# Feed-forward products of a vision tower: 192 features as 128 + 64, the 64s in opposite halves of the array

## The edit

In the feed-forward stage the features are split 128 and 64 in place of 96 and 96. Keys, values and four of the six up blocks become a matmul over 128 rows and a rest over 64; two rests, which use opposite row halves of the array (rows 0 to 63, rows 64 to 127) and write to different PSUM banks, are put side by side, and all eight rests of a step stand in one stretch. Up blocks 4 and 5 and the query keep two matmuls per product (a second one over 128 rows, half of them zero). Biases of keys and of the up blocks move from contraction rows into ScalarE's evictions, which become one instruction per half; those of the query go into VectorE's operation. The key sets lie 128 wide, which makes logits three matmuls in place of four. ScalarE's second gelu moves behind three copies. Each step also loads one more row per image, and the feed-forward stage's loads begin after its first preparations on VectorE.

In the tokenizer all six weight pieces are loaded ahead of the second input; attention's weights are loaded one per two items from item 18 on in place of all at once; the position tables go from item 34 to item 71 and the key sets from item 74, every second item, to item 83, two in three items.

```diff
-        weights(1)
-        weights(2)
-        load(1)
-        weights(3)
-        weights(4)
-        load(2)
-        weights(5)
+        for t in range(1, KT):
+            weights(t)
...
-    pool.wait_ge(w_ready, 1)
...
+        pool.wait_ge(tok_psum, 18 + 2 * n)
         pool.dma_start(dst, src).then_inc(aw_loaded, 16)
...
-    H_AT, T_AT, LN_AT, X_AT, K_AT = 32, 34, 46, 62, 74
+    H_AT, T_AT, LN_AT, X_AT, K_AT = 32, 71, 46, 62, 83
+    def first_keys(n):
+        j = -(-(n - K_AT) * 2 // 3)
+        return j if 0 <= j < JOBS and K_AT + 3 * j // 2 == n else None
...
+            sp.dma_start(urow[r][0:1], ranks_d[i, 3:4]).then_inc(f_slot[r], 16)
...
+        sp.wait_ge(row_ready, 6)
         for s in STEPS:
             if live(s + 2): load_c(s + 2, s % 2)
...
-            for t3, part in enumerate(((0,), (0, 1), (1,))):
+            for t3, f in enumerate((0, 0, 1)):
                 o = psum[0:QT, L0 if t3 < 2 else L1, (t3 % 2) * NT:(t3 % 2 + 1) * NT]
-                for k in part:
-                    h = HQ * (t3 - k)
-                    t = mm(o, qblk[:, k, h:h + HQ, :], kT[r][:, k], start=(k == part[0]), stop=(k == part[-1]))
+                t = mm(o, qblk[:, HQ * t3:HQ * (t3 + 1), :], kT[r][:, f], start=True, stop=True)
...
+        def c_up_full(i):
+            pe.wait_ge(c_n2T, i + 1)
+            after(pe, c_g[2], i)
+            after(pe, c_out, i)
+            for n in range(2):
+                for e in range(2):
+                    mm(up_out(n, e), W1[:, n, e], n2T[:, e], start=(n == 0), stop=False, skip_group_check=True)
+        def a_full(i, r):
+            pe.wait_ge(a_nT, i + 1)
+            after(pe, d_h, i - 1)
+            after(pe, b_cm, i - 1)
+            for f in range(2):
+                mm(k_out(f), Wk[:, f], nT[r][:, f], start=True, stop=False, skip_group_check=True)
+            for f in range(2):
+                mm(v_out(f), nT[r][:, f, f * TC:(f + 1) * TC], Wv[:, f], start=False, stop=False, skip_group_check=True)
+        def c_up_rest(i):
+            for n in range(2):
+                t0 = mm(up_out(n, 0), W1_rest[high, n], n2T[high, 1], start=False, stop=True, skip_group_check=True)
+                t1 = mm(up_out(n, 1), W1_rest[low, n], n2T[low, 0], start=False, stop=True, skip_group_check=True)
+            t0.then_inc(c_up[0], 1)
+            t1.then_inc(c_up[1], 1)
+        def a_rest(i, r):
+            mm(k_out(0), Wk_rest[high], nT[r][high, 1], start=False, stop=True, skip_group_check=True)
+            mm(k_out(1), Wk_rest[low], nT[r][low, 0], start=False, stop=True, skip_group_check=True)
+            mm(v_out(0), nT[r][high, 1, 0:TC], Wv_rest[high], start=False, stop=True, skip_group_check=True).then_inc(a_k_ps, 1)
+            mm(v_out(1), nT[r][low, 0, TC:NT], Wv_rest[low], start=False, stop=True, skip_group_check=True).then_inc(a_v_ps, 1)
...
-            if live(c): c_upward(c, 0)
-            if live(c): c_upward(c, 1)
-            if live(a): a_keys(a, r)
-            if live(a): a_values(a, r)
+            if live(c): c_up_full(c)
+            if live(a): a_full(a, r)
+            if live(c): c_up_rest(c)
+            if live(a): a_rest(a, r)
...
-            if live(c): c_upward(c, 2)
+            if live(c): c_up_last(c)
...
-            sa(gT[:, 2 * n:2 * n + 2, :], psum[:, (U0, U1, U0)[n], 0:2 * NT].rearrange("p (e n) -> p e n", e=2),
-               ACT.Gelu).then_inc(c_g[n], 1)
+            for e in range(2):
+                u = 4 + e if n == 2 else 2 * e + n
+                t = sa(gT[:, u, :], psum[:, (U0, U1, U0)[n], e * NT:(e + 1) * NT], ACT.Gelu, bias=gbias[:, u:u + 1])
+            t.then_inc(c_g[n], 1)
...
+            act.wait_ge(a_v_ps, i + 1)
             after(act, b_log, i - 1)
-            cp(kT[r], psum[0:HF, KB, 0:2 * NT].rearrange("p (f n) -> p f n", f=2)).then_inc(a_k, 1)
+            for f in range(2):
+                t = sa(kT[r][:, f], psum[:, (VB, KB)[f], 0:NT], ACT.Identity, bias=kbias[:, f:f + 1])
+            t.then_inc(a_k, 1)
```

More of the change, by code:

```diff
@@ L127, in sync @@
         load(0)
-        weights(1)
-        weights(2)
-        load(1)
-        weights(3)
-        weights(4)
-        load(2)
-        weights(5)
+        for t in range(1, KT):
+            weights(t)
         sp.dma_start(bias, io["tokb"].partition_broadcast(128)).then_inc(bias_loaded, 16)
-        for n in range(3, len(items)):
+        for n in range(1, len(items)):
             load(n)
@@ L714, in _ @@
                     sp.wait_ge(kb_stored[1], 16 * 2 * NG)
-                    ffn.load_weight(sp, n)
+                    for n in range(2 * n, min(2 * n + 2, ffn.LOADS)):
+                        ffn.load_weight(sp, n)
                 if t - (NG - 1) * NH == 76:
@@ L724, in _ @@
                     rows_out(g - 1, n)
-                if rank_step(t, 18) is not None:
-                    slots_out(rank_step(t, 18))
+                if rank_step(t, 22) is not None:
+                    slots_out(rank_step(t, 22))
                 if rank_step(t, 26) is not None:
@@ L936, in between @@
                     x_in(0, n - X_AT)
-                if n >= K_AT and (n - K_AT) % 2 == 0 and (n - K_AT) // 2 < JOBS:
-                    x_bias(0, (n - K_AT) // 2)
+                if first_keys(n) is not None:
+                    x_bias(0, first_keys(n))
             tok.tensor(pe, between)
@@ L1059, in between @@
                     take_xT(0, n - X_AT)
-                if n >= K_AT and (n - K_AT) % 2 == 0 and (n - K_AT) // 2 < JOBS:
-                    take_bias(0, (n - K_AT) // 2)
+                if first_keys(n) is not None:
+                    take_bias(0, first_keys(n))
             tok.scalar(act, between)
@@ L1508, in ring @@
         return [halves(rows, cols) for _ in range(2)]
[L1510 to L1513, removed]
-    W2 = take(FT * D).rearrange("p (t n) -> p t n", t=FT)
[L1515 to L1519, removed]
+    KO, KM, EXTRA = HF + 3, HF, 2
+    Wk, Wk_rest = halves(128, 128), take(128)
+    Wv, Wv_rest = halves(128, D), take(D)
+    Wq, Wo = halves(128, D), halves(KO, D)
+    Wm0, Wm1 = take(D), [take(D) for _ in range(2)]
+    W1 = take(4 * 128).rearrange("p (n e m) -> p n e m", n=2, e=2)
+    W1_rest, W1_last = take(2 * 128).rearrange("p (n m) -> p n m", n=2), halves(128, 2 * 128)
+    W2 = take(FT * D).rearrange("p (t n) -> p t n", t=FT)
+    orows, crows = take(D)[HF:KO], take(KM)[HF:KO]
+    kbias, qbias, vbias, gbias = take(2), take(2), take(2)[0:HF], take(FT)
     bf2 = take(D)
-    bmat, b2mat = halves(HF, KA), halves(HF, KB1)
-    gcol = {n: take(2)[0:HF] for n in ("g1c", "b1c", "g2c", "b2c")}
+    bmat, vmat = halves(128, KO), halves(HF, KO)
+    gcol = {n: take(3) for n in ("g1c", "b1c", "g2c", "b2c")}
+    g1c, b1c, g2c, b2c = (gcol[n] for n in ("g1c", "b1c", "g2c", "b2c"))
     slots = take(TOPK)[0:TC]
     slot_of = take(1)
-    own = take(4 * HQ + H1)[0:HF]
-    own_q = own[:, 0:4 * HQ].rearrange("p (k h) -> p k h", k=2)
-    own_v = own[:, 4 * HQ:]
+    own_q, own_v = take(2 * HQ), take(H1)[0:HF]
     mhalf = take(2)[0:TC]
@@ L1536, in feed_forward @@
     hc, hd = ring(TC, D), ring(TC, D)
-    nn = ring(TC, KA + HF)
+    nn = ring(TC, D)
     n0, res, rb, hh, oo = ring(TC, D), ring(TC, D), ring(TC, D), ring(TC, D), ring(TC, D)
-    n2 = halves(TC, D + 1)
+    n2 = halves(TC, D)
     st, mv = halves(TC, 6), halves(TC, 2)
     ve, rs = take(2)[0:TC], take(2)[0:TC]
-    nT, kT, vv = ring(KA, NT), ring(HF, NT), ring(TC, D)
-    n2T = halves(KB1, NT)
+    nT, kT, vv = ring(128, NT), ring(128, NT), ring(TC, D)
+    n2T = halves(128, NT)
     rankrow = [take(2 * NT).rearrange("p (k n) -> p k n", k=2) for _ in range(2)]
     slotrow, scorerow = [a[:, 0] for a in rankrow], [a[:, 1] for a in rankrow]
-    sel, mixT = ring(TC, TOPK + 1), ring(KM, NT)
-    nsel = ring(KA, TOPK + 1)
-    qblk = take(4 * HQ * TOPK)[0:HF].rearrange("p (k h j) -> p k h j", k=2, h=2 * HQ)
+    sel, mixT = ring(TC, TOPK + 1), ring(128, NT)
+    urow = [take(NT)[0:32] for _ in range(2)]
+    nsel = ring(128, TOPK + 1)
+    qblk = take(H1 * TOPK).rearrange("p (h j) -> p h j", h=H1)
     nmax, esum, einv = take(3)[0:QT], take(3)[0:QT], take(3)[0:QT]
@@ L1590, in load_weight @@
     def load_weight(sp, n):
[L1592 to L1597, removed]
+        wk, wv, wq, wm = io["Wk"], io["Wv"], io["Wq"], io["Wm"]
+        up = io["W1"].rearrange("k (n e m) -> k n e m", e=2, m=128)
+        weights = [(Wk[:, 0], wk[0:128, 0:128]), (Wk[:, 1], wk[64:D, 64:D]),
+                   (Wk_rest[low], wk[0:64, 64:D]), (Wk_rest[high], wk[128:D, 0:128]),
+                   (Wv[:, 0], wv[0:128, :]), (Wv[:, 1], wv[64:D, :]),
+                   (Wv_rest[low], wv[0:64, :]), (Wv_rest[high], wv[128:D, :]),
+                   (Wq[:, 0], wq[0:128, :]), (Wq[high, 1], wq[128:D, :]),
+                   (Wm0, wm[0:128, :]), (Wm1[0][high], wm[128:D, :]),
+                   (Wo[0:HF], io["Wo"].rearrange("(f p) n -> p f n", p=HF)),
```

(129 more changed lines are left out.)

130 lines of the change are left out of this document (71 added, 59 removed).

## The program it belongs to

```python
normed = _ln(hidden_states, g1, b1)
scores = sigmoid(normed @ Wr + br)                 # lowest 29 tokens are selected
kk = normed @ Wk + bk                              # keys   (12 heads of 16)
v  = normed @ Wv + bv                              # values
q  = normed @ Wq + bq                              # needed for the selected tokens alone
attn_out = softmax(q kk^T / 4) v @ Wo + bo
mix_out  = (normed + scores * pooled) @ Wm + bm
h  = hidden_states + where(selected, attn_out, mix_out)
n2 = _ln(h, g2, b2)
out = h + gelu(n2 @ W1 + bf1) @ W2 + bf2           # W1: 192 x 768, six up blocks of 128
```

## Baseline

| what | before |
|---|---|
| device time, median of 3 runs | 4187.66 us (4186.77 to 4192.99) |
| the profiled execution's own time / its span | 4191.1 / 4189.3 us |
| TensorE matmul busy (PE) | 4121.2 us, 98% |
| VectorE (DVE) / ScalarE (ACT) / GpSimd (POOL) busy | 2372.8 / 2078.9 / 1099.3 us |
| chain that ended last | PE 94%, DMA 2%, ACT 2%, DVE 1%, issue 1% |
| DMA moved, mean | 217.80 MB, 52 GB/s |
| granted TensorE clock, mean | 0.994 of full |

### Its profile

One profiled execution on the slowest core, in us unless ns is written; L12 is line 12 of the kernel. 1 busy time (PEld: TensorE's weight loads), 2 busy tenths in 40 slices (PEclk: granted clock), 3 DMA queues, 4 the chain that ended last, 5 costly groups with the idle time before them and its releaser, 6 DMA issues.

```text
span 4189.3 us, 87079 instructions
## 1 busy us (share of the span) xinstructions
PE 4121.2 (98%) x30428; PEld 3920.2 (94%) x30428; DVE 2372.8 (57%) x7283; ACT 2078.9 (50%) x6762; POOL 1099.3 (26%) x1434
## 2 busy tenths in 40 slices
PE   7999999999999999999999999999999999999999
PEld 6899999999999999999999999999899999999999
DVE  4216545656655665664665665567655555555554
ACT  0116655655555465565555555555334444444443
POOL 1003222232232232223223223223223222222222
PEclk8999999999999999999999999999999999999999
DMA  7762121112112012112111211112211111111110
GB/s 219 200 175 58 36 50 30 39 41 48 34 36 58 19 44 51 28 48 51 30 37 39 51 32 39 44 21 59 53 36 39 39 39 39 39 39 38 38 37 25
DMA packets 255420, 217.80 MB, mean 52 GB/s; under 512 B 58655, under 2 KB 241609, under 8 KB 254806
## 3 DMA queue, kind: packets, MB, share of 16 engines
q1 hardware_dynamic: 237556, 195.77, 19.4%
q10 hardware_dynamic: 16128, 11.42, 0.9%
q0 software_dynamic: 1312, 5.04, 0.4%
HBM read 143.56 MB, written 68.57 MB: 51 GB/s over the span
## 4 chain that ended last, share of the span: by engine, by line
PE 94%; DMA 2%; ACT 2%; DVE 1%; issue 1%; SPq 0%; POOL 0%; ACTq 0%; DVEq 0%; POOLq 0%
PE banks L888 12%; PE banks L919 11%; PE banks L928 6%; PE banks L1841 6%; PE banks L897 6%; PE banks L152 5%; PE banks L874 5%; PE banks L774 4%; PE banks L1771 3%; PE banks L1772 3%; PE banks L870 3%; PE banks L871 3%; PE banks L809 2%; PE banks L811 2%; PE banks L1736 2%; PE banks L872 2%
## 5 line engine op out<-in xcount | busy, mean ns | idle before, releaser
L1134 POOL TENSOR_TENSOR arena<-arena 98x392 f32<-98x392 f32 x768 | 646.0, 841 | 2043.5 <-DVE arena L1206 2043.5
L1027 ACT ACTIVATE arena<-banks,arena 98x196 f32<-98x196 f32 x1536 | 637.9, 421 | 645.3 <-DVE arena L1201 641.4
L888 PE MATMUL banks<-arena 96*98 96x196 f32 x3072 | 662.6, 338 | 3.8 <-DMA arena<-bias_rows 3.7
L919 PE MATMUL banks<-arena 98*96 98x196 f32 x3072 | 636.0, 329 | 0.9 <-DVE arena L1211 0.9
L1201 DVE TENSOR_REDUCE arena<-banks 98x2 f32<-98x392 f32 x768 | 425.6, 554 | 277.9 <-PE banks L888 276.1
L888 PEld LDWEIGHTS banks<-arena 96*98 96x98 f32 x3072 | 454.9, 164 | 52.2 <-issue 5.9
L919 PEld LDWEIGHTS banks<-arena 98*96 98x96 f32 x3072 | 440.9, 163 | 5.6 <-DVE arena L1211 1.4
L1211 DVE COPY arena<-banks 98x392 f32<-98x392 f32 x768 | 426.8, 556 | 1.7 <-PE banks L897 1.7
L897 PE MATMUL banks<-sb_ident,arena 98*98 98x98 f32 x3072 | 386.2, 247 | 4.2 <-POOL arena L1134 2.2
L1188 DVE COPY arena<-banks 64x196 f32<-64x196 f32 x384 | 135.5, 353 | 429.0 <-PE banks L876 428.5
L897 PEld LDWEIGHTS banks<-sb_ident,arena 98*98 98x98 f32 x3072 | 325.5, 127 | 36.9 <-POOL arena L1134 6.2
(11 more groups left out here) (248 smaller groups left out, 8745.5 us busy)
## 6 DMA issues: line engine op xcount, KB each, us to landing
arena<-in_xI SPq DMA_DIRECT2D x72, 384.0 KB, 3.9
bias_rows<-arena SPq DMA_DIRECT2D x32, 588.0 KB, 4.1
arena<-bias_rows SPq DMA_DIRECT2D x256, 73.5 KB, 2.6
sum_rows<-arena SPq DMA_DIRECT2D x256, 73.5 KB, 2.5
arena<-sum_rows SPq DMA_DIRECT2D x128, 147.0 KB, 2.5
arena<-h_attended SPq DMA_DIRECT2D x128, 147.0 KB
arena<-h_by_class SPq DMA_DIRECT2D x210, 72.0 KB
arena<-router_slots SPq DMA_DIRECT2D x64, 196.0 KB, 3.5
```

What stands on the lines that cost most here:

```text
L888: t = mm(psum[0:TC, L0 + k % 2, c * NT:(c + 1) * NT], qx[0:KQ, h, c * TC:(c + 1) * TC], kx[0:KQ, h, :], start=True, stop=True)
L919: t = mm(psum[0:KQ, bank_of(pair_use(u)), (k % 2) * NT:(k % 2 + 1) * NT], vx[0:TC, kc, k % H1, :], pT[0:TC, k % 2, kc, :], start=(kc == 0) ...
L1027: e = nc.scalar.activation(prob[0:TC, k % 3, c, :], psum[0:TC, L0 + k % 2, c * NT:(c + 1) * NT], ACT.Exp, bias=nmax[0:TC, k % 3, c:c + 1], ...
L1134: tt(pr, pr, prec[0:TC, k % 3].rearrange("p (c o) -> p c o", o=1).broadcast_to([TC, 2, NT]), ALU.mult).then_inc(prob_ok, 1)
```

## Expected

TensorE was taken to bound the kernel where the change acts, the feed-forward steps. 87 us from the steps + 10 at the start - 3 for later loads = 94 us saved, giving 4094 us, range 4066 to 4128.

## Timing with the edit

Run time went down by 1.2%.

The changed kernel takes 4141.09 us (median of four runs, 4135.51 to 4143.10) against 4188.81 us before (also four runs): a ratio of 0.9883, 95% interval 0.9866 to 0.9900. That is 47.7 us saved; 94 were forecast, and the time lies above the range of 4066 to 4128.

A forecast was written before the change was run, and what follows sets the result against it.

The forecast's parts named there:

- The sum per step: Feed-forward step: five streams of about 0.33 us fewer, 1.65 us, less 0.29 us, leaves 1.36 us per step.
- The price of the stretch: Feed-forward rests: entering and leaving their stretch costs 0.29 us, once per step, read from the attention projections' pairs.
- So the time follows the number of matmuls that stream one after another: Feed-forward steps on TensorE: a 196-column matmul issues every 0.34 us whatever its rows, so matmul count sets the time.
- the term of 87 us: Feed-forward stage: 1.36 us saved per step, 87 us over 64 images.
- it idles about half of a step; I expect the chains to fit, with the mix's merge and the first gelu the tightest: ScalarE in feed-forward steps: more and shorter evictions and a moved second gelu still fit; no cost counted.
- the 30 us that TensorE idled in the first 100 us: Kernel start: spread weight loads leave the inputs more room, bytes stay the same; 10 us of the idling counted as gain.
- Loads that start later cost perhaps 3 us: Beginning of the feed-forward stage: later loads cost perhaps 3 us, once.
- The strongest way to the other side: Feed-forward: each shorter step waits 2 us for VectorE or ScalarE, nets 0.6 us more, 4226 us; chance of slower 0.04.
- the shared banks: Rival's cause in feed-forward steps: shared banks tie up blocks to the result's read and keys to the merge; 2 us wait.
- two guessed terms: Outside the steady steps: 10 us gained in the first 100 us, and 3 us lost to later feed-forward loads.

## Afterwards

### Why the prediction was right in direction and wrong in size

The direction was right, and so was what was said of the products that were named; the size was not: 94 us forecast, 47.7 measured. The main cause is one that the sum did not contain: the 128-wide layout makes the gather (the product that picks out the selected tokens) and the query, which have 29 or 30 moving columns, dearer by 0.40 us per step, about 26 us in all. Two smaller losses, 14.5 us in long steps and 7.4 us at attention's end, were also missing. Narrowing those two products, moving VectorE's leftover work and leaving out the small bias matmuls brought the kernel together to 4098.5 us. That this is near the forecast of 4094 is no proof of its sum: two of the edits leave out work that the change needs, and two terms of the sum were off the other way.

The two profiled executions, stretch by stretch:

| stretch of the trace | before, us | after, us | difference |
|---|---|---|---|
| start to first logits | 304.6 | 292.5 | -12.1 |
| first to last logits | 2685.0 | 2692.4 | +7.4 |
| last logits to first feed-forward turn | 45.9 | 46.1 | +0.2 |
| first to last feed-forward turn, 63 steps | 1101.3 | 1055.3 | -46.0 |
| from there to the end | 52.5 | 53.6 | +1.1 |

Point by point:

- The sum per step was one logits matmul less and eight rests as four pairs, less 0.29 us for entering and leaving their stretch: 1.36 us. The products named there did that: logits went from 1.33 to 1.00 us, and up blocks, keys and values together from 5.34 to 4.28, in sum 1.39 us less. The price of the stretch was nearly right as well: the four pairs take 1.61 us where 1.32 would be the ideal, and the first record of the gather behind them takes 0.08 us more besides. When the rests were put into two stretches instead of one, the step grew by 0.40 us, so it is a price by stretch and not by pair. The Trainium skill's page "TensorEngine Tiling (Array Packing)", section Key Properties, says that a change of tiling mode drains TensorE; the trace agrees in that about 0.1 us is lost on the way into a stretch and again on the way out.
- "So the time follows the number of matmuls that stream one after another": shapes did not enter. This is the step that failed, and with it the term of 87 us; the two products whose count stayed the same were put at nothing. For 192 or 196 moving columns the count held. With 30, a record of the gather came every 0.087 us at 98 stationary columns and comes every 0.112 at 128: 25 ns for 30 columns more, so its price follows the stationary width. Gather and query grew from 0.63 and 0.62 to 0.92 and 0.81 us per step, 0.48 in all, of which 0.08 is that first record behind the rests. With both cut to 96 columns (32 features of each half left out), matmul counts and moving columns left as they were, they took 0.70 and 0.62, the step fell from 16.73 to 16.33 and the kernel from 4141.1 to 4115.7 us; the 60 steady steps make 24 us of that. These 0.40 us are what was missing from the per-step term: 1.36 was forecast, 0.95 came. The Trainium skill's page "TensorE: Matmul & The Clock Gate", section LDWEIGHTS, says that a weight load takes its columns divided by 1.2 in ns, whatever the contraction; an estimate from it for 30 columns is 25 ns, and the traces show 25.
- Of ScalarE it said: "it idles about half of a step; I expect the chains to fit, with the mix's merge and the first gelu the tightest". In most steps they fit. The tightest chain is another: VectorE's maxima, ScalarE's exponentials, then ScalarE's copy of the turned (transposed) tokens, on which the keys wait. Four up matmuls after the turn instead of eight leave the keys due 1.3 us earlier. Where VectorE has leftover router work of the attention stage at the step's end, 1.8 us in eight early steps and shorter pieces in images 18 to 27, that chain comes late and TensorE waits: early steps of 17.9 us (the first 18.6) where 16.73 is possible, slower even than the 17.68 of before, where the same work cost nothing. With the work moved to a gap behind the gather's eviction all of these but the first (16.83) took 16.73 us, the excess over the 60 steps fell from 14.5 to 0.1 us, and the kernel took 4125.8. A share of busy time could not show this; the order of work around the step's end could.
- Attention's end was not in the sum. The biases are now made by matmuls of one moving column, with switches between full and half rows, in the last attention image; the two longest sets take 2.2 and 3.4 us, and behind each of these the granted clock falls (0.67 and 0.65 on average over 4 us, 1.00 in the kernel before). The stretch from first to last logits lost 7.4 us; with the small matmuls left out it took 10.2 us less (the kernel before spends 5.2 us on preparations of its own there), and the kernel 4134.2 in one run.
- Of the 30 us that TensorE idled in the first 100 us, 10 were counted as gain, a choice with no working behind it, so that its nearness is luck: 12.1 us came before the first logits, with TensorE busy for 81.5 of the first 100 us instead of 70.3. Which part of the tokenizer's edits did it was not tested.
- "Loads that start later cost perhaps 3 us": the gap from the last logits to the first turn is 46.1 us instead of 45.9; no such cost is seen, and that term was a guess too.
- The strongest way to the other side, shorter steps that wait for VectorE or ScalarE, was there in kind, though not by the shared banks that it named: it ruled 17 of the 63 steps, not all of them.

More than half of the forecast's gap of 46 us thus lies in two products that were taken as unchanged (26 us), and the rest in the main, 22 us less the 5 by which two guessed terms were too low, in two places next to the change that were not looked at: the leftover work of the stage before and the preparations for the new one. About 3 us are in none of these.

### What to carry to other kernels

A change of layout that makes long products cheaper also changes every short product that uses the same tiles: list all readers of the tile, and for those with few moving columns count stationary columns, not matmuls. When a stage's steps get shorter, look at the steps that also carry leftovers of the stage before; their slack is spent first, and a gap elsewhere in the same step may take the work for nothing. Rests in opposite halves of the array pay off when they stand together: each stretch costs about 0.4 us here, a pair saves 0.33.

### What the hardware showed that was not expected

- Records of a float32 matmul with 30 moving columns come every 0.112 us at 128 stationary columns, every 0.087 at 98 and every 0.085 at 96. With one moving column, five in a row at 128 come every 0.112 us as well: between 1 and 30 moving columns only the stationary width counts here. But transposes with 98 moving columns take 0.085 us each at 98 and at 128 (first turns, 0.34 us for four in both kernels).
- A set of 16 one-column records took 2.2 us (2942.22 to 2944.41), about 0.14 us each with its switches between full and half rows, and the granted clock was 0.67 from 2944 to 2948 us although TensorE counts as busy throughout; without the set it was 1.00.
- The way into and out of half rows costs about 0.1 us at each of four places: ahead of the first pair, between its first record and its second, behind the last pair, and in the first full matmul.
